# Copying the accumulated heads out of PSUM on VectorE instead of ScalarE

## The edit

VectorE copies o_ps to heads at the head of block 0 (first half) and block 4 (second half) of the next frame, before that block's first row maximum. ScalarE keeps only the two copies of the last frame.

```diff
@@ ScalarE, at the end of a block
-                    if e == 7:
+                    if n == PAIRS - 1 and e == 7:
                         take_heads(n, 0)
-                    elif n > 0 and e == 3:
-                        take_heads(n - 1, 1)
@@ VectorE
+            def take_heads(n, c):
+                dve.wait_ge(pv_done, n * 4 + 2 * (c + 1))
+                at_least(dve, projected, (n - 1) * 2 + c + 1)
+                nc.vector.tensor_scalar(heads[:, half(c)], o_ps[:], 1.0, None, ALU.mult).then_inc(o_taken, 1)
+
@@ VectorE, at the head of a block
+                    if n > 0 and e == 0:
+                        take_heads(n - 1, 0)
+                    elif n > 0 and e == 4:
+                        take_heads(n - 1, 1)
                     row_max(block, 0)
```

## The program it belongs to

```python
x = x + _L0_attn_ref(_layernorm(x), Wq, Wkv, Wo, bo)      # B, N, D = 4, 1024, 128; H, Dh = 16, 64
...
s = jnp.einsum('bhid,bhjd->bhij', q * scale, k)
gm = jax.lax.stop_gradient(jnp.max(s, axis=-1, keepdims=True))       # over all 1024 keys
p = jnp.where(causal_mask, 0.0, jnp.exp(s - gm))
num = jnp.einsum('bhij,bhjd->bhid', p, v)
out = num / (jnp.sum(p, axis=-1, keepdims=True) + EPS)
return out.transpose(0, 2, 1, 3).reshape(B, N, H * Dh) @ Wo + bo
```

## The kernel as it stood

| what | value |
|---|---|
| median of 3 runs | 1252.59 us (1252.14 to 1253.52) |
| the profiled execution: its time | 1253.35 us |
| the profiled execution: its span | 1251.6 us |
| TensorE matmul busy | 1210.4 us (97%) |
| VectorE busy | 959.4 us (77%) |
| ScalarE busy | 880.6 us (70%) |
| GpSimd busy | 672.1 us (54%) |
| copies of o_ps to heads, ScalarE | 64, median 597 ns |

### Its profile

One profiled execution on the slowest core, in us unless ns is written; L12 is line 12 of the kernel. 1 busy time (PEld: TensorE's weight loads), 2 busy tenths in 40 slices (PEclk: granted clock), 3 DMA queues, 4 the chain that ended last, 5 costly groups with the idle time before them and its releaser, 6 DMA issues. The chain is left out here.

```text
span 1251.6 us, 36032 instructions
## 1 busy us (share of the span) xinstructions
PE 1210.4 (97%) x14392; PEld 897.8 (72%) x14392; DVE 959.4 (77%) x1938; ACT 880.6 (70%) x1879; POOL 672.1 (54%) x814
## 2 busy tenths in 40 slices
PE   4899999999999999999999999999999999988998
PEld 2577777777777777777777777777777767766777
DVE  5877777777777777777777777777777878998775
ACT  2677777777777777777777777777777787864221
POOL 1665555555555556555565555555565555533343
PEclk9999999999999999999999999999999999999999
DMA  7212221122222222112211222222221221204231
GB/s 199 52 44 49 48 52 35 37 53 52 52 52 52 53 52 52 44 48 48 52 33 38 52 53 52 53 52 52 53 48 48 48 48 42 46 2 118 65 117 42
DMA packets 39526, 68.42 MB, mean 55 GB/s; under 512 B 8161, under 2 KB 18465, under 8 KB 39361
## 3 DMA queue, kind: packets, MB, share of 16 engines
q1 hardware_dynamic: 35136, 64.03, 20.6%
q10 hardware_dynamic: 4224, 2.10, 0.5%
HBM read 13.54 MB, written 2.23 MB: 13 GB/s over the span
## 5 line engine op out<-in xcount | busy, mean ns | idle before, releaser
L656 DVE TENSOR_REDUCE neg_max<-s_ps 128x1 f32<-128x1024 f32 x512 | 621.3, 1214 | 240.1 <-PE s_ps L923 239.7
L373 POOL TENSOR_SCALAR probs<-probs,rden 128x128 f32<-128x128 f32 (+7 forms) x512 | 376.5, 749 | 468.8 <-DVE rden L673 468.8
L461 ACT COPY probsT<-turned 128x128 f32<-128x128 f32 (+7 forms) x512 | 325.4, 636 | 201.3 <-PE turned L937 200.8
L452 ACT ACTIVATE probs<-s_ps,neg_max 128x1024 f32<-128x1024 f32 (+7 forms) x512 | 380.8, 744 | 63.8 <-DVE s_ps L662 36.9
L962 PE MATMUL o_ps<-probsT,v 128*64 128x128 f32 (+1 forms) x3456 | 293.9, 308 | 0.0
L937 PEld LDWEIGHTS turned<-ident,probs 64*128 64x128 f32 x4608 | 204.0, 138 | 110.3 <-issue 70.4
L962 PEld LDWEIGHTS o_ps<-probsT,v 128*64 128x64 f32 x3456 | 212.1, 137 | 93.4 <-issue 70.0
L937 PE MATMUL turned<-ident,probs 64*128 64x64 f32 x4608 | 238.8, 227 | 5.2 <-POOL probs L373 3.7
L923 PE MATMUL s_ps<-k_high,q_high 64*128 64x512 f32 x512 | 233.5, 456 | 9.5 <-DMA k_low_swap<-k_low 6.6
L923 PE MATMUL s_ps<-k_high_swap,q_high_swap 64*128 64x512 f32 x512 | 233.5, 456 | 0.3 <-ACT probs L452 0.2
L923 PE MATMUL s_ps<-k_low_swap,q_high_swap 64*128 64x512 f32 x512 | 202.0, 395 | 0.0
(11 more groups left out here) (162 smaller groups left out, 1436.6 us busy)
## 6 DMA issues: line engine op xcount, KB each, us to landing
q_high_swap<-q_high SPq DMA_DIRECT2D x64, 256.0 KB, 3.5
q_low_swap<-q_low SPq DMA_DIRECT2D x64, 256.0 KB, 4.4
k_high_swap<-k_high SPq DMA_DIRECT2D x64, 128.0 KB, 2.2
k_low_swap<-k_low SPq DMA_DIRECT2D x64, 128.0 KB, 2.3
probsT<-weight_rows SPq DMA_DIRECT2D x64, 128.0 KB, 3.1
stream<-in_L_attn_x SPq DMA_DIRECT2D x4, 512.0 KB, 6.1
out<-wqk ACTq DMA_DIRECT2D x8, 256.0 KB, 2.3
wo<-in_L_attn_Wo SPq DMA_DIRECT2D x1, 512.0 KB, 6.7
```

Source lines behind the costliest of these rows:

```text
L373: nc.gpsimd.tensor_scalar(pr[:, 0:(t + 1) * P], pr[:, 0:(t + 1) * P], rden[:, s % STEPS:s % STEPS + 1], 1.0, ALU.mult, ALU.mult).then_inc( ...
L452: nc.scalar.activation(probs[s % P_SLOTS][:, 0:(t + 1) * P], s_ps[k][:, 0:(t + 1) * P], ACT.Exp, bias=neg_max[:, s % STEPS:s % STEPS + 1], ...
L461: nc.scalar.copy(probsT[group % 3][:, row:row + t + 1, block % 2, :].rearrange("p j (r q) -> p r j q", r=2), turned[:, :, 0:(t + 1) * DH]. ...
L656: nc.vector.tensor_reduce(neg_max[:, s % STEPS:s % STEPS + 1], s_ps[k][:], AX.X, ALU.max, negate=True)\
```

## Measured

New time over old: 1.0017, so close to no change.

The changed kernel took 1255.23 us (median of 17 runs, 1252.59 to 1259.19) against 1252.59 us (17 runs, 1251.98 to 1255.69): a ratio of 1.0017, with a 95% interval from 1.001 to 1.0025. The whole spread of the changed kernel's runs, 6.6 us, is larger than the difference of the medians, 2.6 us. The span of an execution is the time from its first to its last instruction, and its mean clock is the clock granted to TensorE as a share of the full one.

What follows compares the result with a forecast made beforehand. TensorE was taken to bound the attention, its matmuls busy for 97% of the span. A cost of 0 to 0.1 us per frame over 31 frames, likeliest near 0.4 us in all, gave 1253.0 us, range 1250.5 to 1256.5.

Steps and rivals of the forecast that it cites:

- ScalarE gains nothing from being rid of the copies: Blocks 0 and 4: ScalarE, rid of 37 us of copies, still waits for TensorE's transposes; at most 0.1 us comes free.
- Block 4 hides the copy: Block 4: VectorE idles 1.18 us before the row maximum, so a copy of 0.60 to 0.68 us is hidden.
- Block 0 makes the row maximum 0.15 to 0.2 us late: Block 0: only 0.46 us is free on VectorE after the add, so the copy delays the row maximum by 0.15 to 0.2 us.
- The slack at block 1 nearly covers the delay: Block 1: the exponentials' sum is read 0.26 us before TensorE asks for that tile, nearly covering block 0's delay.
- the slower outcome of about 1259 us: Block 1: smaller slack in most frames lets the whole 0.2 us reach TensorE; slower by over 0.2% had chance 0.27.
- the multiplication: Whole attention: a cost of 0 to 0.1 us per frame, taken over 31 frames, gives 0 to 3 us, likeliest near 0.4.

## Looking back

### Why the prediction was right, and what it had wrong

**The outcome.** No change worth a measurement was predicted, 1253.0 us with 0 to 3 us of cost; 1255.23 us was measured, a ratio of 1.0017 (1.001 to 1.0025), within 0.2% by its middle, and slower rather than faster. So little changes because ScalarE idled for TensorE anyway, and because the copies on VectorE either fit into its idle time before the row maxima or delay them by less than the next block makes up. The attention runs in 32 frames of 8 blocks, both counted from 0. The exception is the last frame, 31: there VectorE comes to the row maxima of blocks 0 and 4 without idle time, and the copies cost 0.3 and 0.6 us. Six traces settle it: from the first row maximum of frame 30 to the last of frame 31 it takes 71.50 and 71.49 us in two traces of the kernel before, 72.35 and 72.33 us in two of the changed kernel, 71.49 us when only the four copies of these two frames go back to ScalarE, and 72.31 us when only these four are on VectorE. The cost of 0.85 us lies within the predicted 0 to 3 us by luck: the prediction had it spread over all frames.

**The rest of the 2.6 us.** The profiled execution of the changed kernel is 1.9 us longer than that of the kernel before: 0.66 us before frame 1, 0.48 us in frames 1 to 29, 0.85 us in frames 30 and 31, and 0.1 us less behind them. The start is not the change's: it takes 67.37 and 67.87 us in two traces of the kernel before, 68.03 and 67.44 us in two of the changed kernel. In frames 1 to 29 the changed kernel exceeds the kernel before by 0.15 to 0.5 us, and so do the kernels with the late copies back on ScalarE and with only one column copied. Part of that belongs to the change, for it comes at the same blocks in all these traces and at none of them in the traces of the kernel before; its cause is open.

The medians differ by more. Repeated on another occasion, change against before gave a ratio of 1.0002 (0.9994 to 1.0011), and the kernel before moved by itself between medians of 1252.37 and 1254.15 us. What goes with the time of an execution of one kernel is TensorE's mean granted clock: spans of the unchanged kernel are 1250.2 to 1251.0 us at 0.992 and 1254.2 to 1255.3 us at 0.986. A straight line through 58 executions of the kernel before and 28 of the changed one (span against mean clock, and a constant for the change) gives 0.69 us for each 0.001 of clock and 0.84 us for the change, with a standard error of 0.16 us. On the executions of one chip alone it gives the same 0.84 us, with an error of 0.19 us. That agrees with the 0.85 us of the last two frames, and leaves room for the few tenths of the frames before them. By the same line the 1.8 us left of the first difference of medians would be 0.0026 of mean clock. The clocks of that series of the kernel before are not known, so this share is argued and not shown; and whether the change makes low-clock executions more frequent stays open. Over the executions with a known clock the mean is 0.98969 for the kernel before and 0.98936 for the changed one, worth 0.2 us by the line.

**ScalarE gains nothing from being rid of the copies: right.** The step was that it idles for TensorE's transposes anyway. Its idle time for them grew from 201.3 to 230.2 us, nearly all of the 29.7 us of busy time that it lost. With VectorE copying one column instead of 512, and so almost no price on the other side, frames 1 to 29 took 979.31 us, no less than with the full copy (979.26 and 979.09 us) or in the kernel before (978.78 and 978.94 us).

**Block 4 hides the copy: right in the middle frames, wrong in frame 31.** Of about 1.2 us of VectorE's idle time there, 0.45 us is left behind the copy in frames 1 to 27, but for one frame with 0.62 us. In block 4 of frame 31 VectorE comes from the weight splits with no idle time, and the copy moves the row maximum by 0.61 us; GpSimd's scaling waits for the denominators (the sums of the exponentials) behind it, and TensorE for GpSimd, 0.76 us instead of 0.18. All of the delay stays.

**Block 0 makes the row maximum 0.15 to 0.2 us late: the mechanism was right, the size was off.** It came 0.05 us late, in the frame shown and on average over frames 2 to 27. The prediction added whole recorded durations behind each other, 0.68 us for the add and 0.60 to 0.68 us for the copy. Back to back, the starts are 0.60 us apart (572.86 to 573.46 us) and the copy's is 0.59 us before the row maximum's: the recorded ends overlap the next start by 0.08 us.

**The slack at block 1 nearly covers the delay: right, and larger than read.** It was read as 0.26 us. In the changed kernel the 0.05 us is made up by block 1, so the slower outcome of about 1259 us, in which 0.2 us reaches TensorE in every frame, did not come. With a reduction added before each copy the kernel took 1268.35 us, a ratio of 1.0125. The row maximum came 0.66 us late, 0.42 us of it was made up by block 1, and each frame grew by 0.33 us in the end.

**The step that failed** is the multiplication: one middle frame was taken for all 31. The sum was 0 to 0.1 us per frame. By the copy's own time it should have been nothing for frames 1 to 30 and 0.9 us for frame 31, and the 0.3 us on average by which frames 1 to 29 grew is not the copy's time. The program text gave the hint: in frames 30 and 31 VectorE does other work between the blocks. In the kernel before, VectorE has no idle time in front of the row maxima of blocks 0 and 4 of frame 31.

### What to carry to other kernels

Work can move to an engine for nothing only where, in every repetition, that engine idles in front of the instruction behind it, or what waits for that instruction has slack; look also at the first and the last repetitions, where other stages begin to fill the same gap. When durations are added along a busy engine, add the distances between starts rather than recorded durations. When a difference is of the size of the spread of the old kernel's own runs, set the two traces side by side by the starts of one instruction that both have, stage by stage: here repeated traces agreed within 0.02 us over the last two frames and within 0.2 us over the 29 before them, where medians of 10 to 29 runs moved by up to 1.8 us on their own.

### What the hardware showed that was not expected

- One and the same kernel has executions up to 5 us apart that go with TensorE's mean granted clock: 1250.2 us at 0.992, 1255.3 us at 0.986. The clock drops lie in the start, in the last two frames and behind the attention; between 80 and 1060 us the granted clock was 1.00 in every trace. The start, in windows of the kernel after (stretch, length, busy us and instructions of PE, PEld, DVE, ACT and POOL, granted clock, DMA share and GB/s):

```profile
0.00:40.00 40.00, 20.90 (x102) 12.02 (x102) 25.14 (x83) 13.10 (x26) 7.24 (x15) 0.87 0.57 155
40.00:80.00 40.00, 37.20 (x424) 26.22 (x426) 33.85 (x69) 28.88 (x62) 28.14 (x31) 0.96 0.17 41
80.00:1060.00 980.00, 978.80 (x12422) 717.63 (x12422) 782.37 (x1547) 726.39 (x1572) 559.93 (x698) 1.00 0.20 49
```

and of the second trace of the kernel before:

```profile
0.00:40.00 40.00, 21.56 (x106) 12.44 (x106) 26.33 (x87) 13.94 (x26) 7.13 (x15) 0.91 0.57 155
40.00:80.00 40.00, 37.63 (x423) 26.57 (x424) 32.44 (x65) 28.94 (x62) 28.24 (x30) 0.91 0.17 41
```

The two differ in how the time at 1.2 instead of 2.4 GHz is spread over the two stretches. The first copy on VectorE starts at 67.0 us, so the difference before 40 us is not the change's. The Trainium skill, page "TensorE: Matmul & The Clock Gate", section "What's actually happening", says that the gate judges activity on a count that runs freely and is not restarted when a kernel begins, so that the moment of a switch varies from run to run. Mean clocks from 0.986 to 0.993 in executions of the unchanged kernel fit that; no run here shows the cause.

- VectorE's copy of 128x512 from PSUM took 0.68 us where ScalarE's took 0.60, and the VectorE instruction behind it started 0.59 to 0.61 us after the copy's start. The Trainium skill, page "VectorE: DVE Perf Modes", section "The DRAIN you can't avoid", says that the next VectorE operation does not start until the pipe has emptied, and that one which is not held back starts earlier. The trace shows the second: the recorded end of an operation lies 0.08 us behind the start of the next (the add starts at 572.86 us, lasts 0.68 us, and the copy starts at 573.46 us); the measured distance of starts is the one to add up.
